# W_q's load and the short rows behind W_k's first half, three reorderings of the work beside TensorE, and a last tile in two halves

### What does this kernel compute?

```python
xn = _ln(x, ln_w, ln_b)
q = xn @ Wq + bq
k = xn @ Wk + bk + (1.0 - src_mask) * -1000000.0
q = softmax(q.reshape(b, t, h, dh), axis=-1)      # over the 64 values of a head
k = softmax(k.reshape(b, t, h, dh), axis=1)       # over the 2048 tokens
v = ((xn @ Wv + bv) * src_mask).reshape(b, t, h, dh)
att = einsum('bnhd,bnhl->bhdl', k, v)             # 64x64 per head
y = einsum('bnhd,bhdl->bnhl', q, att).reshape(b, t, d)
scale, shift = split(silu(emb) @ W_emb + b_emb)
hh = _ln(y, ln2_w, ln2_b) * (1.0 + scale) + shift
return x + silu(hh) @ W_out + b_out
```

### What does the change do?

- The first two tiles of x come in one transfer each, with a semaphore of its own for the first. W_q is issued by SyncE, once the first half of W_k has landed, and the short rows after it; before, ScalarE issued W_q directly behind W_k, and SyncE the short rows directly behind x.
- On VectorE, the work on tiles 2 and 3 is in another order: the low part of tile 4 comes ahead of the statistics' steps, and tile 3's statistics come behind its keys and queries.
- The last query product of sequence 0 goes to bank TB, so that it no longer waits for the sum of the one before; the first `product_g` takes its banks in the order 0, 3, 1, 2.
- At the second seam VectorE takes `y_raw` and `silu` ahead of `keys_top`, and `out_tile(HT - 2)` ahead of the masked tiles and the keys less their maximum.
- `LATE` goes from 2 to 3: tile 29's output normalisation moves from ScalarE to VectorE.
- The last output tile is multiplied, added and stored in two halves of 256 columns, in two banks.

```diff
--- before.py
+++ after.py
@@ -29,6 +29,7 @@
     H = D // DH
     YW = P + 2
     YS = 2 * P
+    HD = D // 2
     XR = 8
     YR = 6
     SR = T
@@ -56,7 +57,7 @@
 
     YF = 8
 
-    LATE = 2
+    LATE = 3
 
     def nth_chunk(chunks, b, n):
 
@@ -212,6 +213,7 @@
             o_ps o_ok res_b""".split()
         s = {n: sem(n) for n in names}
         x_pair = [sem(f"x_pair{j}") for j in range(XR // 2)]
+        x_first = sem("x_first")
         res_in = [sem(f"res_in{t}") for t in range(RR)]
         res_late = [sem(f"res_late{t}") for t in range(XR // 2)]
         stored = [sem(f"stored{t}") for t in range(RR)]
@@ -227,6 +229,8 @@
         def x_use(b, state, n):
 
             k = 2 * T * b + T * state + n
+            if k == 0:
+                return 0, x_first, 16
             return k % XR, x_pair[k // 2 % (XR // 2)], 16 * (k // XR + 1)
 
         block = ctx.enter_context(nc.Block())
@@ -260,7 +264,11 @@
             def spread(v, to, done):
                 sp.dma_start(to, v.rearrange("(o d) -> o d", o=1).broadcast_to([P, D])).then_inc(s[done], 16)
 
-            load_x(0, 0, 0)
+            for n in range(2):
+                sp.dma_start(x_in[:, n, :], x_tok[:, n, :]).then_inc((x_first, x_pair[0])[n], 16)
+            sp.wait_ge(s["wk_in0"], 16)
+            sp.dma_start(wq_raw, wq.rearrange("(c p) n -> p c n", p=P)).then_inc(s["wq_in"], 16)
             for v, at in ((ln2_w, LN2W), (ln2_b, LN2B), (b_emb, BEMB)):
                 n = v.shape[0] // P
                 sp.dma_start(vec_rows[at - FIRST:at - FIRST + n, :], v.rearrange("(c p) -> c p", p=P)).then_inc(s["vec_in"], 16)
@@ -310,12 +318,18 @@
             sp.wait_ge(s["g_ps"], 2 * T)
             for m in range(2 * T - XR, 2 * T, 2):
                 load_late(m)
-            for m in range(HT, 2 * T):
+            for m in range(HT, 2 * T - 1):
                 store(m)
                 if m > HT:
                     refill(m - 1)
+            m = 2 * T - 1
+            for k in range(2):
+                c = slice(HD * k, HD * k + HD)
+                sp.wait_ge(s["o_ok"], m + 1 + k)
+                sp.dma_start(out_tok[:, m, c], res_of(m)[:, c]).then_inc(stored[m % RR], 16)
             for t in range(RR):
-                sp.wait_ge(stored[t], 16 * ((B * T - t + RR - 1) // RR))
+                sp.wait_ge(stored[t], 16 * ((B * T - t + RR - 1) // RR + (t == m % RR)))
 
 
         @block.scalar
@@ -331,7 +345,6 @@
             for half in range(2):
                 act.dma_start(wk_raw[:, 2 * half:2 * half + 2, :],
                               wk.rearrange("(c p) n -> p c n", p=P)[:, 2 * half:2 * half + 2, :]).then_inc(s[f"wk_in{half}"], 16)
-            act.dma_start(wq_raw, wq.rearrange("(c p) n -> p c n", p=P)).then_inc(s["wq_in"], 16)
 
             def normalise_x(b, n):
                 at, _, _ = x_use(b, 0, n)
@@ -734,7 +747,7 @@
             def x_tile_stats(b, n):
                 at, landed, value = x_use(b, 0, n)
                 dve.wait_ge(landed, value)
-                c = nth_chunk(XC[:1], 0, n) - 1
+                c = nth_chunk(XC[b:b + 1], 0, n) - 1
                 first, _ = XC[b][c]
                 tile_stats(x_in[:, at, :], xst_of(b, c), n - first, "xstat")
 
@@ -793,7 +806,7 @@
                 dve.wait_ge(s["q_ps"], m + 1)
                 if m > 1:
                     dve.wait_ge(s["q_exp"], m - 1)
-                dve.tensor_tensor(qs[:, n % 2, :], ps[:, TB if m == 1 else QB, :], bq_all[:], ALU.add).then_inc(s["q_sum"], 1)
+                dve.tensor_tensor(qs[:, n % 2, :], ps[:, TB if m in (1, T - 1) else QB, :], bq_all[:], ALU.add).then_inc(s["q_sum"], 1)
 
             def q_top(b, n):
                 m = T * b + n
@@ -1016,13 +1029,14 @@
             q_add(0, 2)
             q_top(0, 2)
             x_part(0, 1)
+            zT_low(0, 4)
             x_part_end(0, 1)
-            x_part_end(0, 2)
             for n in range(3, T):
-                if n + 1 < T:
+                if 3 < n < T - 1:
                     zT_low(0, n + 1)
-                x_part(0, n)
-                x_part_end(0, n)
+                if n > 3:
+                    x_part(0, n)
+                    x_part_end(0, n)
                 if 10 <= n < 10 + len(XC[0]):
 
                     x_masked(0, n - 10)
@@ -1032,6 +1046,10 @@
                 if n < T - 2:
                     q_add(0, n)
                     q_top(0, n)
+                if n == 3:
+                    x_part_end(0, 2)
+                    x_part(0, 3)
+                    x_part_end(0, 3)
                 if n == 3:
                     dve.wait_ge(s["sig_ok"], 1)
                     dve.scalar_tensor_tensor(out=semb_t[:], in0=semb_t[:], scalar=1.0, in1=cols[:, COND:MASK],
@@ -1106,14 +1124,14 @@
                 if t == 1:
                     condition_scale()
 
-            keys_top(1)
             y_raw(T - 1)
             silu(HT - 1)
+            keys_top(1)
+            out_tile(HT - 2)
             masked_z(1, 0)
             k_less_max(1, 0)
             masked_z(1, 1)
             k_less_max(1, 1)
-            out_tile(HT - 2)
             zm_low(1, 0)
             q_add(1, T - 1)
             ek_low(1, 0)
@@ -1178,7 +1196,12 @@
                     y_raw(m + 8)
                 if 2 * T - LATE <= m + 5 < 2 * T:
                     normalise_late(m + 5)
-            out_tile(2 * T - 1)
+            m = 2 * T - 1
+            dve.wait_ge(s["res_b"], m + 1)
+            for k, bank in enumerate((o_bank(m), ps[:, YB, :])):
+                c = slice(HD * k, HD * k + HD)
+                dve.wait_ge(s["o_ps"], m + 1 + k)
+                dve.tensor_tensor(res_of(m)[:, c], bank[:, c], res_of(m)[:, c], ALU.add).then_inc(s["o_ok"], 1)
 
 
         @block.tensor
@@ -1226,7 +1249,9 @@
 
             def product_q(b, n):
                 m = T * b + n
-                if m >= 2:
+                if m == T - 1:
+                    pe.wait_ge(s["q_sum"], 2)
+                elif m >= 2:
                     pe.wait_ge(s["q_sum"], m if m > 2 else 1)
                 if b and n == 0:
 
@@ -1237,7 +1262,7 @@
                 for f in range(NB):
                     if m == 0:
                         pe.wait_ge(s["wq_lo_ok"], f + 1)
-                    last = split_product(ps[:, TB if m == 1 else QB, :], (zT_hi[:, n % 2, f, :], zT_lo[:, n % 2, f, :]),
+                    last = split_product(ps[:, TB if m in (1, T - 1) else QB, :], (zT_hi[:, n % 2, f, :], zT_lo[:, n % 2, f, :]),
                                          (wq_hi[:, f, :], wq_lo[:, f, :]), f == 0, f == NB - 1)
                 last.then_inc(s["q_ps"], 1)
 
@@ -1297,9 +1322,12 @@
                 m = T * b + n
                 pe.wait_ge(s["ek_lo_ok"], m + 1)
                 pe.wait_ge(s["zm_lo_ok"], m + 1)
-                for j in (0, 2, 1, 3) if n == 0 else range(NB):
+                for j in ((0, 2, 1, 3) if b else (0, 3, 1, 2)) if n == 0 else range(NB):
                     if n == 0 and j == 1:
-                        pe.wait_ge(s["q_sum"], T * b + T)
+                        pe.wait_ge(s["q_sum"], T * b + T - (1 - b))
+                    if n == 0 and j == 2 and b == 0:
+                        pe.wait_ge(s["q_sum"], T)
                     if n == 0 and j == 2 and b:
                         pe.wait_ge(s["eqT1_ok"], T - 2)
                     if n == 0 and j == 3 and b:
@@ -1396,6 +1424,16 @@
                     pe.wait_ge(s["gT_d"], 4)
                 if m == 0:
                     pe.wait_ge(s["wo_lo_ok"], NB)
+                if m == 2 * T - 1:
+                    pe.wait_ge(s["y_ok"], 2 * T)
+                    for k, bank in enumerate((o_bank(m), ps[:, YB, :])):
+                        c = slice(HD * k, HD * k + HD)
+                        for f in range(NB):
+                            last = split_product(bank[:, c], (blk(h_hi(m), f), blk(h_lo(m), f)),
+                                                 (wo_hi[:, f, c], wo_lo[:, f, c]), f == 0, f == NB - 1)
+                        last.then_inc(s["o_ps"], 1)
+                    return
                 for f in range(NB):
                     last = split_product(o_bank(m), (blk(h_hi(m), f), blk(h_lo(m), f)),
                                          (wo_hi[:, f, :], wo_lo[:, f, :]), f == 0, f == NB - 1)
```

### What did one profiled run look like?

One profiled execution on the slowest core, in us unless ns is written; L12 is line 12 of the kernel. 1 busy time (PEld: TensorE's weight loads), 2 busy tenths in 40 slices (PEclk: granted clock), 3 DMA queues, 4 the chain that ended last, 5 costly groups with the idle time before them and its releaser, 6 DMA issues.

```text
span 478.4 us, 7328 instructions
## 1 busy us (share of the span) xinstructions
PE 459.6 (96%) x2478; PEld 369.9 (77%) x2478; DVE 359.7 (75%) x875; ACT 264.8 (55%) x489; POOL 137.4 (29%) x152
## 2 busy tenths in 40 slices
PE   3999999999999999999999999999889999999997
PEld 1677876885788878888888888888668868888875
DVE  5779976775977956979678668676798727898953
ACT  3634331331888523347555665655789913778882
POOL 0413311121200000104223233332211133676675
PEclk9999999999999999999999999999999999999999
DMA  7955410113132200110203212121322041233222
GB/s 246 355 174 205 166 45 1 45 44 111 45 130 90 89 29 17 46 44 1 82 30 133 88 46 88 46 88 46 124 86 77 0 139 61 90 131 130 93 90 88
DMA packets 23029, 43.50 MB, mean 91 GB/s; under 512 B 1928, under 2 KB 2000, under 8 KB 22992
## 3 DMA queue, kind: packets, MB, share of 16 engines
q1 hardware_dynamic: 21904, 40.93, 24.9%
q10 hardware_dynamic: 1088, 2.10, 1.3%
HBM read 34.64 MB, written 8.39 MB: 90 GB/s over the span
## 4 chain that ended last, share of the span: by engine, by line
PE 80%; DVE 11%; issue 4%; ACT 2%; DMA 1%; POOL 0%; ACTq 0%; DVEq 0%
PE ps L1188 21%; PE ps L1190 21%; PE ps L1189 20%; PE ps L1193 8%; PE ps L1367 4%; PE ps L1292 1%; DMA y<-in_L_cond_Wk_dram 1%; PE ps L1245 1%; DVE kf L896 1%; DVE res L956 1%; DVE ek_lo L837 1%; ACT ps L428 1%; PE ps L1345 1%; PE ps L1264 1%; DVE th L950 1%
## 5 line engine op out<-in xcount | busy, mean ns | idle before, releaser
L606 POOL TENSOR_TENSOR qs<-qs,qmax 128x512 f32<-128x512 f32 x32 | 35.5, 1111 | 171.9 <-DVE qmax L801 171.9
L1188 PE MATMUL ps<-ek_hi,zm_hi 128*128 128x512 f32 x128 | 50.9, 397 | 2.0 <-DVE ek_lo L837 2.0
L1188 PE MATMUL ps<-wk_hi,zT_hi 128*128 128x512 f32 x124 | 51.1, 412 | 1.7 <-DVE kf L782 1.7
L1188 PE MATMUL ps<-wq_hi,zT_hi 128*128 128x512 f32 x128 | 51.9, 405 | 0.3 <-DVE qs L796 0.3
L324 ACT ACTIVATE zT_hi<-ps 128x512 fp32r<-128x512 f32 x32 | 19.1, 596 | 57.9 <-PE ps L1193 57.9
L1190 PE MATMUL ps<-wq_hi,zT_lo 128*128 128x512 f32 x128 | 50.2, 392 | 0.0
L1189 PE MATMUL ps<-wq_lo,zT_hi 128*128 128x512 f32 x128 | 49.9, 390 | 0.0
L1190 PE MATMUL ps<-ek_hi,zm_lo 128*128 128x512 f32 x128 | 49.9, 390 | 0.0
L1189 PE MATMUL ps<-ek_lo,zm_hi 128*128 128x512 f32 x128 | 49.9, 390 | 0.0
L1190 PE MATMUL ps<-wk_hi,zT_lo 128*128 128x512 f32 x124 | 48.7, 393 | 0.0
L1189 PE MATMUL ps<-wk_lo,zT_hi 128*128 128x512 f32 x124 | 48.3, 390 | 0.0
(11 more groups left out here) (242 smaller groups left out, 1174.3 us busy)
## 6 DMA issues: line engine op xcount, KB each, us to landing
x_in<-in_x_dram SPq DMA_DIRECT2D x36, 512.0 KB, 3.5
res<-in_x_dram SPq DMA_DIRECT2D x24, 256.0 KB, 2.7
out_dram<-res SPq DMA_DIRECT2D x24, 256.0 KB, 2.0
out_dram<-x_in SPq DMA_DIRECT2D x8, 256.0 KB, 2.0
y<-in_L_cond_Wk_dram ACTq DMA_DIRECT2D x2, 512.0 KB, 7.1
kf<-in_L_cond_Wq_dram ACTq DMA_DIRECT2D x1, 1024.0 KB, 9.6
eq<-in_L_cond_W_out_dram SPq DMA_DIRECT2D x1, 1024.0 KB, 8.3
wv_mod<-in_L_cond_Wv_dram SPq DMA_DIRECT2D x1, 1024.0 KB, 10.5
```

Source lines behind the costliest of these rows:

```text
L606: pool.tensor_tensor(q_heads, q_heads, qmax[:, n % 2, :].unsqueeze(2).broadcast_to([P, H, DH]), ALU.subtract).then_inc(s["q_shift"], 1)
L1188: pe.matmul(o, a[0], bb[0], start=start, stop=False)
```

### What were the times without the change?

| what | before |
|---|---|
| median of 3 runs | 478.76 us (478.68 to 478.78) |
| the profiled execution: its own time, its span | 480.19 us, 478.4 us |
| TensorE busy | 459.6 us, 96% of the span |
| VectorE, ScalarE, GpSimd busy | 359.7, 264.8, 137.4 us |
| TensorE busy in 0 to 12 us | 3.88 us |
| in 28 to 46 us (18 us) | 17.03 us |
| in 106 to 118 and 118 to 131 us (12 and 13 us) | 11.00, 12.44 us |
| in 330 to 342 and 342 to 354 us (12 us each) | 10.26, 10.24 us |
| in 450 to 466 and 466 to 478 us (16 and 12 us) | 15.44, 9.19 us |
| from issue to landing, median: half of W_k (512 KB), W_q (1024 KB), a pair of x tiles (512 KB) | 7.1, 9.6, 3.5 us |

### Faster or slower?

The edit hardly moved the run time (-0.42%).

The changed kernel takes 476.63 us (median of 6 runs, 476.02 to 478.08) against 478.76 us before (6 runs, 478.37 to 479.12). The ratio is 0.9958, with a 95% interval of 0.9946 to 0.9970: faster by 0.4%, or 2.1 us, where 4.4 us were forecast.

What follows compares the result with a forecast made beforehand. TensorE, busy for 96% of the span, was taken as the bound, so only its waits could be won. The terms sum to -4.5 us, 474.3 us; the forecast was 474.4 us, 8 times in 10 between 472.8 and 476.4 us.

Steps and rivals of the forecast that it cites:

- the second seam: At the second seam, TensorE's 1.4 us wait for an output tile's sum goes, the sum running ahead of other VectorE operations: -1.4 us.
- the loads: At the start, W_k's first half lands about 1.7 us sooner and the chain behind it moves with it: -1.7 us.
- the wait for the keys' sum at the fourth tile: At the fourth tile, most of one 1.0 us wait goes with the statistics moved behind the keys' sum: -0.8 us.
- The first seam: The last query product no longer waits, but the state product still needs VectorE's low part of the keys: -0.1 us.
- Tile 29 on VectorE: Moving tile 29 to VectorE takes away one of three waits for ScalarE's normalisation: -0.3 us.
- The last tile: In the last tile the final sum halves from 0.69 us, while 24 narrow products may take 0.1 us more: -0.2 us.

Runs made afterwards that it cites:

- the second trace of before: The kernel before, unchanged, traced a second time: span 477.3 us, 479.12 us in all.

### Why was the prediction wrong?

The forecast was 474.4 us, and the measured time is 476.63 us. Faster was right, but the gain was 2.1 us where 4.4 us were forecast. Tiles are counted from 0; the two seams are the passages into the state of sequence 0 and of sequence 1.

**The main cause of the gain is the second seam.** With VectorE's order at that seam (into the state of sequence 1) changed alone, the kernel took 476.71 us against 478.90 us (ratio 0.9954); with it put back and everything else changed, it took 478.98 us (ratio 0.9999). Before, TensorE stood 1.4 us at the output product of tile 11, because VectorE did the output sum of tile 10 only behind two masked tiles and two subtractions of the keys' maximum. Now the sum runs right behind the key maximum, and TensorE does not stand there at all. One of the masked tiles in between also took 1.36 us in the second trace of before, beside a GpSimd subtraction; in the changed kernel the two take 0.78 and 0.53 us. The forecast had 1.4 us for this seam, for this wait, and that step held; traces show 1.8 us and the times about 2.2 us. A new wait of 0.9 us for ScalarE's scale and shift, at the next turned tile, takes back part, but 1.1 us come again in the first state products, as VectorE's work there also runs earlier. The forecast had neither of these two, so that its figure comes near is partly luck.

**The step that failed first: the loads, forecast at -1.7 us, brought nothing measurable.** With the loads changed alone the kernel took 478.43 us against 478.79 us, ratio 0.9999 (0.9984 to 1.0013); -1.7 us would be a ratio of 0.9964, outside the interval. The argument was that TensorE waits for W_k's first half until 8.37 us because W_q shares the DMA engines with it, and that it would land 1.7 us sooner, by the 7.1 us of a half of W_k against 3.5 us of an equal pair of x tiles. Three things were wrong in it.

- The two figures were not of like things. The 7.1 us is the median of the two halves, and the first took 6.62 us; the 3.5 us is the median of x pairs over the whole kernel, while the x pairs issued in the first 24 us took 5.1 us (median).
- The 8.37 us was one execution's number, of an execution that took 1.4 us more than the kernel's median. A second trace of the same kernel starts at 7.02 us, and the kernel before with only the seam changed at 6.47 us. With the new loads the five traces have 6.53, 6.46, 7.84, 6.28 and 6.21 us. The means are 7.3 us with the old loads and 6.7 us with the new, and either varies by more than 1 us.
- A chain stands beside W_k's: x tiles 4 to 7 are issued after W_q has landed, and the statistics of tiles 2 to 5 wait for tiles 4 and 5, and the first query product waits for those statistics, whose scratch lies in its bank of PSUM. W_q issued behind W_k's half takes 5.0 to 5.6 us more; the second trace of before has W_q landed at 11.00 us, the kernel with the loads alone at 11.99 us. So an early W_k is lost again as a wait of 0.4 us at the first query product with the loads alone, and of 1.4 us in the changed kernel with the seam put back. The chain doesn't bind in every execution: the trace of the changed kernel has no wait there. That product starts at 23.14, 21.79 and 21.56 us with the old loads (mean 22.2) and at 21.06, 21.51, 22.77, 20.99 and 21.97 us with the new (mean 21.7). About 0.5 us is left, less than the spread. Whether it is real stays open.

On sharing, the Trainium skill, page "DMA: Bandwidth & Descriptors", section "Queues, rings and completion order", says that each DMA engine takes turns between the queue rows that have work, a packet at a time. No run here separates W_q's share from that of x and the short rows; what the traces show is that W_k's half took 6.62, 5.27 and 4.7 us with W_q behind it in ScalarE's queue, and 4.49 to 6.09 us in five traces without: the two ranges overlap.

**The second step that failed: the wait for the keys' sum at the fourth tile (tile 3), forecast to go for -0.8 us. In the traces the new order costs about 0.6 us.** The wait was misread to begin with: the longest of the two waits for the keys' sum, 1.0 us, stood near 110 us; ahead of the keys of tile 4 there were 0.7 us and another 0.3 us for the low part of z. They are gone, and TensorE's lead rises by 1.4 us. But the statistics, pushed behind tile 3's keys and queries, now meet GpSimd's subtractions: two VectorE steps of 4 columns took 1.04 and 1.22 us instead of 0.16 us, and each ended 0.02 us after a GpSimd operation of 128x512 had ended. VectorE goes from there to the sum of tile 4's keys without standing still, and TensorE waits 1.2 us for that sum; with a shorter wait ahead of it 2.0 us are lost. VectorE sets the pace here. From the two statistics behind the queries of tile 2 to the sum of tile 4's keys it has the same operations in either order, and they took 10.9 us in the second trace of before and 11.8 us in the changed kernel, 0.3 us of them idle. The old order met GpSimd as well (a step of 4 columns took 0.75 us and one of 16 columns 1.04 us, which take 0.28 and 0.18 us in the changed kernel), but lost less by it. With GpSimd's W_out operation moved away from there the 1.22 us step took 0.16 us, VectorE needed 10.7 us, and TensorE was ahead by 1.1 us more. The lengthened steps agree with the Trainium skill, page "SBUF — State Buffer", section "SBUF: two separate sides", which says that VectorE and GpSimd lock a shared pair of ports for a whole instruction, and that a VectorE operation with two inputs in SBUF needs it against a GpSimd operation that reads SBUF. The kernel with the W_out operation moved took 475.87 us, 0.8 us less than the changed one, with intervals that overlap. With the old order back in the changed kernel the traced stage was 0.57 us shorter, while the time, 477.31 us, was 0.7 us longer than 476.63 us, with intervals that overlap; so the 0.6 us is shown by traces alone. That the order does not bring 0.8 us follows from another time: with these 0.8 us, the 0.6 us that tile 29 and the end bring, and nothing for the loads, the changed kernel with the second seam put back would be 1.4 us faster than before, and its ratio of 0.9999 (0.9987 to 1.0012) leaves room for 0.6 us.

**The small terms came near their forecasts.** The first seam, forecast at -0.1 us, brought 0: the query product starts 0.6 us earlier, but the state behind it waits for VectorE's low part of the keys, which ends at 121.33 us against 121.46 us before and so hardly moved. Tile 29 on VectorE, forecast at -0.3 us, brought 0.3 us. The last tile, forecast at -0.2 us, brought 0.3 us by the traces, but not by the shorter sum. Its products started 0.2 us later than the lead allowed, because GpSimd had their low part ready only then; the narrow products took 3.17 us from first start to the last sum's start against 3.05 and 3.09 us for wide ones; the sum of 0.42 instead of 0.69 us made up for both, and the lead is 2.3 us before the last tile and 2.2 us at the end of its last sum. The 0.3 us come from the store behind it: 128 KB landed in 1.7 us, 256 KB in 2.0 us. These two parts were not run alone. Together with the opening's 0.5 us and the fourth tile's 0.6 us of loss they leave 0.5 us of gain, which the time with the second seam put back (ratio 0.9999, 0.9987 to 1.0012) cannot tell from nothing.

In sum the forecast's -4.5 us become, by the traces, -0.5 to -0.7, +0.6, 0, -1.8, -0.3 and -0.3 us: -2.3 to -2.5 us, against -2.1 us measured; the second trace of before lies 0.4 us over its median.

### What carries over to other kernels?

One trace of a wait for a transfer is one draw: before pricing it, compare the traced execution's own time with the median, and if it is off by as much as the gain hoped for, suspect the opening. When a load is moved behind another, follow what is issued on its landing, not only who reads it. A reordering that takes a wait away is judged one tile further on, by the start times of the same work in both traces; and tiny VectorE steps should be kept out of the time in which GpSimd runs a wide operation.

### What did the runs show of the hardware?

- VectorE steps of 4 columns took 1.04 and 1.22 us instead of 0.16 us while GpSimd ran a 128x512 subtraction; without the second subtraction the second step took 0.16 us. A VectorE subtraction of 128x512 took 1.77 instead of 0.68 us beside one of GpSimd.
- The first half of W_k (512 KB) took 6.62 and 5.27 us in two executions of one program, which took 480.19 and 479.12 us in all.
- Products of 128x256 followed each other every 0.12 us, those of 128x512 every 0.23 us, so halving a product's columns cost 24 of them only 0.1 us over 12.
- A wait row shows less than TensorE lost: the wait of 1.39 us for the output tile's sum, once gone, moved TensorE's start by 1.6 us, since the row counts from a product's modelled end (0.39 us) while products start every 0.23 us.
